# First score pass of a cross-attention kernel in two row halves of the array, with batch 0's beginning written out

## The edit

Three things are done at once.

- The first pass of batches 1 to 7 takes fewer terms and uses two row halves. An even head is multiplied over rows 0 to 63 (four terms, the products of hi and mid with each other), its odd neighbour over rows 64 to 111 (three terms) from tiles of their own, `q_odd` and `k_odd`, and the two matmuls are issued one after the other into two banks. A bank now holds one head and all 256 queries; a pair of banks is filled in one step where two steps filled one each. Batch 0 keeps its 96 rows but takes the new order.
- Six more DMAs for each of batches 1 to 7 fill `q_odd` and `k_odd`, on SyncE's queue. The order of terms in the six-term stack is another one.
- Iterations -3 and -2 are replaced by a function `begin` on TensorE, ScalarE and VectorE. The layer norm of batch 0 is applied by VectorE, its transposes, projections and splits work by halves in four banks that are still unused, and three of batch 0's six q stack DMAs go out on ScalarE's queue. The loads of the late weights come one iteration later, the slots of the tables are others, and the quantisation writes in place.

```diff
 STACK = CORE + 2
-Q_PARTS = (0, 0, 1, 0, 2, 1)
-K_PARTS = (0, 1, 0, 2, 0, 1)
+HALVES = True
+MAIN = 4
+ODD = 3
+ODD_ROW = 64
+Q_PARTS = (0, 0, 1, 1, 0, 2) if HALVES else (0, 0, 1, 0, 2, 1)
+K_PARTS = (0, 1, 0, 1, 2, 0) if HALVES else (0, 1, 0, 2, 0, 1)
 LIVE = 3
 RING = 2 * GROUP
...
+FIRST_AT = {"pool": {"stats1": 0, "ctx": 1}, "sp": {"k0": 0, "k1": 1, "k2": 3, "q0": 2}}
...
-    return usual | BEGIN[engine] if i < 0 else usual
+    return usual | BEGIN[engine] if i == -1 else usual | FIRST_AT.get(engine, {}) if i < -1 else usual
...
+        if HALVES:
+            q_odd, k_odd = (several(2, n, [ODD_ROW + ODD * HD, HEADS // 2, SEQ], BF16) for n in ("q_odd", "k_odd"))
...
+        first_banks = {"k": (ps_s[0][:, 0, :], ps_s[1][:, 0, :]), "q": (ps_s[2][:, 0, :], ps_t[1][:, 0, :])}
...
+        def term_rows(t):
+
+            if not HALVES:
+                return slice(t, CORE, TERMS)
+            return slice(t, MAIN * HD, MAIN) if t < MAIN else slice(MAIN * HD + t - MAIN, CORE, TERMS - MAIN)
...
-                    sp.dma_start(dst[b % LIVE][t:CORE:TERMS, :, :],
+                    sp.dma_start(dst[b % LIVE][term_rows(t), :, :],
                                  parts[name][b % 2][part][:]).then_inc(stacks_in[name][b % LIVE], 16)
+                    if HALVES and b > 0 and t < ODD:
+                        wait(sp, s_done, HEADS * (b - 1))
+                        sp.dma_start({"q": q_odd, "k": k_odd}[name][b % 2][ODD_ROW + t:ODD_ROW + ODD * HD:ODD, :, :],
+                                     parts[name][b % 2][part][:, SEQ:2 * SEQ]).then_inc(odd_in[name][b % 2], 16)
 
             def shift_rows(b, g):
-                sp.wait_ge(shift_made, TURNS * b + g + 1)
                 heads = slice(g * TURN, (g + 1) * TURN)
-                for row, part in ((CORE, shift_hi), (CORE + 1, shift_lo)):
+                for row, part, made in ((CORE, shift_hi, shift_hi_made), (CORE + 1, shift_lo, shift_made)):
+                    sp.wait_ge(made, TURNS * b + g + 1)
                     sp.dma_start(qst[b % LIVE][row:row + 1, heads, :], part[:, g, :]).then_inc(shift_in[g], 16)
 
...
-                        if step == at[f"q{part}"] and here(prep):
+                        if step == at[f"q{part}"] and here(prep) and (prep > 0 or part == 0):
...
+            def first_stack(part, made):
+
+                act.wait_ge(made["q"], DT)
+                for t in [t for t in range(TERMS) if Q_PARTS[t] == part]:
+                    act.dma_start(qst[0][term_rows(t), :, :], parts["q"][0][part][:]).then_inc(stacks_in["q"][0], 16)
+
+            def first_hi(name, bias, m):
+
+                act.wait_ge((first_filled, filled)[m][name], 1)
+                nc.scalar.activation(parts[name][0][0][:, m * SEQ:(m + 1) * SEQ], first_banks[name][m], ACT.Identity,
+                                     bias=bias[:, m:m + 1]).then_inc(hi0_made[name], 1)
+
+            def first_mid(name, m):
+
+                cols = slice(m * SEQ, (m + 1) * SEQ)
+                act.wait_ge(rest0_made[name], m + 1)
+                nc.scalar.activation(parts[name][0][1][:, cols], rest[name][:, cols], ACT.Copy).then_inc(mid0_made[name], 1)
+
+            def first_xnT(s, made):
+
+                act.wait_ge((xnT_first_turned, filled["xnT"])[s], 1)
+                done = nc.scalar.activation(xnT[:, :, s * P:(s + 1) * P],
+                                            ps_m[s][:, 0:DT * P].rearrange("p (d q) -> p d q", d=DT), ACT.Copy)
+                if made:
+                    done.then_inc(made, 1)
 
             def weight_head(name):
...
+            def begin():
+
+                act.wait_ge(wk_in, 32)
+                first_hi("k", bk_s, 0)
+                first_xnT(0, None)
+                first_xnT(1, xnT_made)
+                first_hi("k", bk_s, 1)
+                for m in range(DT):
+                    first_mid("k", m)
+                act.wait_ge(wq_in, 32)
+                for m in range(DT):
+                    first_hi("q", bq_s, m)
+                for m in range(DT):
+                    first_mid("q", m)
+                first_stack(1, mid0_made)
+                first_stack(2, lo0_made)
+                weight_head("k")
+                normalise_x(1)
+                context_head(1)
+                weight_head("v")
+                values(0)
+
...
+            def first_xn(s):
+
+                nc.vector.tensor_scalar(xn[:, s], x_s[:, 0, s], mv1[:, s, 0:1], rstd1[:, s:s + 1],
+                                        ALU.subtract, ALU.mult).then_inc(xn_made, 1)
+
+            def first_rest(name, bias, m):
+
+                cols = slice(m * SEQ, (m + 1) * SEQ)
+                dve.wait_ge(hi0_made[name], m + 1)
+                nc.vector.scalar_tensor_tensor(rest[name][:, cols], first_banks[name][m], bias[:, m:m + 1],
+                                               parts[name][0][0][:, cols], ALU.add, ALU.subtract).then_inc(rest0_made[name], 1)
+
+            def first_lo(name, m):
+
+                cols = slice(m * SEQ, (m + 1) * SEQ)
+                dve.wait_ge(mid0_made[name], m + 1)
+                nc.vector.tensor_tensor(parts[name][0][2][:, cols], rest[name][:, cols], parts[name][0][1][:, cols],
+                                        ALU.subtract).then_inc(lo0_made[name], 1)
 
...
-                nc.vector.tensor_reduce(negmax[:, h // TURN, h % TURN:h % TURN + 2, s], ps_s[n % S_BANKS][:], axis=AX.X,
-                                        op=ALU.max, negate=True).then_inc(s_read, 1)
+                to = negmax[:, t // TURN, t % TURN, :] if HALVES else negmax[:, h // TURN, h % TURN:h % TURN + 2, s]
+                nc.vector.tensor_reduce(to, ps_s[n % S_BANKS][:], axis=AX.X, op=ALU.max, negate=True).then_inc(s_read, 1)
...
+            def begin():
+
+                input_sums(0)
+                statistics(st1, mv1, st1_made, mv1_made, 0, (nmr1_made, 0))
+                dve.wait_ge(rstd1_made, 1)
+                dve.wait_ge(mv1_made, ST)
+                for s in range(ST):
+                    first_xn(s)
+                weight_parts("k", wk_s, wk_in, 32, None)
+                first_rest("k", bk_s, 0)
+                first_rest("k", bk_s, 1)
+                first_lo("k", 0)
+                dve.wait_ge(wq_in, 32)
+                first_rest("q", bq_s, 0)
+                first_lo("k", 1)
+                first_rest("q", bq_s, 1)
+                first_lo("q", 0)
+                first_lo("q", 1)
+                input_sums(1)
+                dve.wait_ge(xn_made, ST)
+                statistics(st1, mv1, st1_made, mv1_made, 1, (nmr1_made, 1))
+                context_cut(1)
+                weight_parts("v", wv_s, wv_in, 32, "k")
 
...
+            def scores_in_halves(b, t):
+
+                if t % 2:
+                    return
+                n = HEADS * b + t
+                wait(pe, s_read, n + 2 - S_BANKS)
+                if t == 0 and b > 0:
+                    pe.wait_ge(odd_in["q"][b % 2], ODD * 16 * ((b + 1) // 2))
+                    pe.wait_ge(odd_in["k"][b % 2], ODD * 16 * ((b + 1) // 2))
+                for s in range(ST):
+                    for j in range(2):
+                        if b == 0:
+                            rows, q_of, k_of, h = slice(0, CORE), qst[0], kst[0], t + j
+                        elif j == 0:
+                            rows, q_of, k_of, h = slice(0, MAIN * HD), qst[b % LIVE], kst[b % LIVE], t
+                        else:
+                            rows, q_of, k_of, h = slice(ODD_ROW, ODD_ROW + ODD * HD), q_odd[b % 2], k_odd[b % 2], t // 2
+                        last = nc.tensor.matmul(ps_s[(n + j) % S_BANKS][:, s, :], q_of[rows, h, s * P:(s + 1) * P],
+                                                k_of[rows, h, :], start=True, stop=True)
+                        if s == ST - 1:
+                            last.then_inc(s_done, 1)
 
...
+            def first_project(name, weights, source, m):
+
+                product(first_banks[name][m], [(weights[:, d, m * P:(m + 1) * P], source[:, d, :]) for d in range(DT)]
+                        ).then_inc((first_filled, filled)[m][name], 1)
+
+            def begin():
+
+                pe.wait_ge(ctx_in[0], 16)
+                pe.wait_ge(wk_in, 32)
+                first_project("k", wk_s, ctx_s[0], 0)
+                for s in range(ST):
+                    pe.wait_ge(xn_made, s + 1)
+                    turn_end(xn[:, s], ident, ps_m[s]).then_inc((xnT_first_turned, filled["xnT"])[s], 1)
+                first_project("k", wk_s, ctx_s[0], 1)
+                stay_fast(IDLE.get((-3, 0), 0))
+                pe.wait_ge(xnT_made, 1)
+                pe.wait_ge(wq_in, 32)
+                for m in range(DT):
+                    first_project("q", wq_s, xnT, m)
+                stay_fast(IDLE.get((-3, 1), 0))
+                pe.wait_ge(wv_in, 32)
+                values(0, 0)
+                stay_fast(IDLE.get((-3, 2), 0))
+                values(1, 0)
+                stay_fast(IDLE.get((-3, 3), 0))
```

(6 more changed lines are left out.)

## What the kernel has to compute

```python
x = x + xattn(_layernorm(x), ctx)
x = x + ffn(_layernorm(x))

# xattn(query, key = value = ctx); q, k, v split into 16 heads of 16
q = split_heads(query @ Wq + bq)
k = split_heads(key @ Wk + bk)
v = split_heads(value @ Wv + bv)
attn = jnp.einsum('bhqd,bhkd->bhqk', q, k) * 0.25
attn = jax.nn.softmax(attn, axis=-1)
x = jnp.einsum('bhqk,bhkd->bhqd', attn, v)
return merge_heads(x) @ Wo + bo

# ffn
scale = jnp.maximum(act_scale, 1e-05)
x_int = jnp.clip(jnp.round(x / scale), -127, 127)
return jnp.einsum('bsi,oi->bso', x_int * scale, ternary_weight - 1.0) + bias
```

## Where the time went without the edit

| | us |
|---|---|
| median of 3 runs | 211.57 (211.48 to 211.86) |
| the profiled execution's own time | 213.03 |
| its span in the profile | 210.0 |
| TensorE matmuls busy (PE) | 194.8 (93%) |
| VectorE busy (DVE) | 157.1 (75%) |
| ScalarE busy (ACT) | 131.4 (63%) |
| GpSimd busy (POOL) | 122.6 (58%) |
| mean share of the 16 DMA engines that the kernel's queue took | 34.3% |
| granted TensorE clock, mean | 0.992 |

### Its profile

One profiled execution on the slowest core, in us unless ns is written; L12 is line 12 of the kernel. 1 busy time (PEld: TensorE's weight loads), 2 busy tenths in 40 slices (PEclk: granted clock), 3 DMA queues, 4 the chain that ended last, 5 costly groups with the idle time before them and its releaser, 6 DMA issues.

```text
span 210.0 us, 4848 instructions
## 1 busy us (share of the span) xinstructions
PE 194.8 (93%) x1673; PEld 136.9 (65%) x1677; DVE 157.1 (75%) x355; ACT 131.4 (63%) x288; POOL 122.6 (58%) x166
## 2 busy tenths in 40 slices
PE   7999799889899999999999999999999998998692
PEld 2556466666477778678867877887775665554451
DVE  1367296997657977889788978888889998525674
ACT  2347220676686879687868786877776696693201
POOL 3722129988506896599559865986674053254441
PEclk9999999999999999999999999999999999999799
DMA  5934525407605720582075207521442001001011
GB/s 163 322 89 132 146 75 151 127 5 219 182 5 142 205 61 1 152 226 82 3 216 162 76 9 226 148 77 29 131 124 75 5 3 51 2 2 53 0 50 50
DMA packets 23639, 20.89 MB, mean 99 GB/s; under 512 B 3648, under 2 KB 23616, under 8 KB 23616
## 3 DMA queue, kind: packets, MB, share of 16 engines
q1 hardware_dynamic: 23616, 20.59, 34.3%
HBM read 5.77 MB, written 2.10 MB: 37 GB/s over the span
## 4 chain that ended last, share of the span: by engine, by line
PE 78%; DVE 9%; issue 4%; SPq 2%; ACT 2%; POOL 2%; DMA 1%; POOLq 0%; ACTq 0%
PE ps_m L927 21%; PE ps_m L1025 14%; PE ps_t L1011 14%; PE ps_s L996 13%; PE ps_t L909 7%; PE ps_m L1043 3%; PE ps_m L1035 3%; DVE negmax L736 3%; SPq L337 2%; DMA qst<-qp 1%; PE ps_m L1004 1%; DVE wf_s L798 1%; POOL xbo L466 1%; DVE bv_wide L860 1%; DVE z L769 1%
## 5 line engine op out<-in xcount | busy, mean ns | idle before, releaser
L736 DVE TENSOR_REDUCE negmax<-ps_s 128x2 f32<-128x512 f32 x128 | 84.0, 682 | 23.3 <-PE ps_s L996 22.6
L644 ACT ACTIVATE probs<-ps_t 128x512 f32<-128x512 f32 x128 | 73.6, 597 | 14.9 <-PE ps_t L1011 14.8
L996 PE MATMUL ps_s<-kst,qst 96*128 96x256 bf16 x256 | 48.5, 272 | 1.5 <-DMA qst<-qp 1.4
L1011 PE MATMUL ps_t<-qst,kst 98*128 98x256 bf16 x256 | 49.1, 274 | 0.7 <-ACT probs L644 0.5
L1025 PE MATMUL ps_m<-probs,vx 128*32 128x256 f32 x512 | 34.3, 385 | 0.9 <-DVE attn_bias L847 0.5
L1011 PEld LDWEIGHTS ps_t<-qst,kst 98*128 98x128 bf16 x256 | 21.1, 97 | 19.7 <-ACT probs L644 8.6
L996 PEld LDWEIGHTS ps_s<-kst,qst 96*128 96x128 bf16 x256 | 24.7, 97 | 7.1 <-issue 1.8
L909 PE MATMUL ps_t<-zero 128*128 128x512 bf16 x97 | 26.2, 408 | 1.4 <-POOL zero L383 1.3
L1025 PEld LDWEIGHTS ps_m<-probs,vx 128*32 128x32 f32 x512 | 13.4, 109 | 13.0 <-issue 3.8
L577 ACT ACTIVATE oT<-ps_m 128x256 f32<-128x256 f32 x32 | 12.2, 382 | 15.3 <-PE ps_m L1025 15.3
L429 POOL TENSOR_TENSOR kp<-kf,kp 128x512 bf16<-128x512 f32 x7 | 9.8, 1404 | 17.8 <-DVE kp L723 17.8
(11 more groups left out here) (140 smaller groups left out, 345.9 us busy)
## 6 DMA issues: line engine op xcount, KB each, us to landing
kst<-kp SPq DMA_DIRECT2D x48, 128.0 KB, 2.5
qst<-qp SPq DMA_DIRECT2D x48, 128.0 KB, 2.4
x_s<-in_x SPq DMA_DIRECT2D x8, 256.0 KB, 3.0
ctx_s<-in_ctxT SPq DMA_DIRECT2D x8, 256.0 KB, 3.3
out<-x_s SPq DMA_DIRECT2D x7, 256.0 KB, 2.4
wk_s<-in_wk SPq DMA_DIRECT2D x1, 256.0 KB, 3.4
wq_s<-in_wq SPq DMA_DIRECT2D x1, 256.0 KB, 3.6
wv_s<-in_wv SPq DMA_DIRECT2D x1, 256.0 KB, 3.4
```

The lines of the kernel that those rows point to most:

```text
L644: nc.scalar.activation(probs[:, s % RING, :], ps_t[s % 2][:].rearrange("p k q -> p (k q)"), ACT.Exp, scale=SCALE).then_inc(exp_done, 1)
L736: nc.vector.tensor_reduce(negmax[:, h // TURN, h % TURN:h % TURN + 2, s], ps_s[n % S_BANKS][:], axis=AX.X, op=ALU.max, negate=True).then_i ...
L996: last = nc.tensor.matmul(ps_s[n % S_BANKS][:, j, :], qst[b % LIVE][0:CORE, h, s * P:(s + 1) * P], kst[b % LIVE][0:CORE, h, :], start=True ...
L1011: last = nc.tensor.matmul(ps_t[h % 2][:, k, :], kst[b % LIVE][0:STACK, h, k * P:(k + 1) * P], qst[b % LIVE][0:STACK, h, :], start=True, st ...
```

## Timing with the edit

Run time went up by 2.0%.

The kernel became slower: a median of 216.0 us (215.01 to 216.38, 3 runs) against 211.57 us (211.48 to 211.86). The ratio is 1.0197, with a 95% interval from 1.0141 to 1.0252. The profiled execution took 216.0 us, its span is 214.2 us.

What follows compares the result with a forecast made beforehand. The prediction took TensorE to bound the middle. From 211.57 us it subtracted 8.5 us for the middle, after new waits, and 2.8 us for the beginning, with the end unchanged: 200.3 us, range 196.5 to 207.0 us.

Steps and rivals of the forecast that it cites:

- TensorE bounds the middle: Middle of the kernel: TensorE is busy for 19.98 of 20 us at full clock, VectorE for 17.22, ScalarE for 15.23.
- Two row halves run side by side: First score pass: each pair of matmuls shares its 0.11 us, taking 1.75 us from each of seven periods, 12.2 us at most.
- The new waits: Middle: TensorE sometimes waits for a maximum as paired banks leave less slack, 0.4 to 0.6 us per batch, leaving 8.5 us gain.
- Six more DMA issues per batch still fit: SyncE's queue: six more issues of about 0.6 us add 3.6 us per batch, which still fits.
- The beginning gains 2.8 us: Start: three issues on another queue give 1.8 us, earlier layer norm and projection by halves about 1 us.
- The strongest case for a slower kernel: Halves don't overlap; paired banks and late row DMAs add 0.7 us in seven batches: 213.7 us; chance of slower 0.07.

## Afterwards

### Why the prediction was wrong

The forecast was 200.3 us, in a range from 196.5 to 207.0 us, with a chance of 0.91 of faster. The kernel took 216.0 us against 211.57 us. The main cause is that the part meant to be cheaper got hardly cheaper for TensorE, 24 ns in a group of four matmuls in place of 220, while the placement that came with it added 0.52 us per batch in which TensorE waits for PSUM banks that VectorE still has to read. With two banks reassigned, and nothing else changed, the kernel took 212.8 us, beside 211.36 us for the kernel before on the same chip.

- **TensorE bounds the middle: right.** It was busy for 19.98 of 20 us before, and the new waits went into the period, 20.4 to 20.9 us.
- **Two row halves run side by side and halve the 0.44 us of four matmuls, 1.75 us per batch: this step failed.** The two of a pair start 3 ns apart, so the array is shared. With both heads in rows 0 to 63, which can't share, the kernel took 225.2 us, and the four took 0.22 us longer. What the forecast left out is the change of the rows in use. The start after the second pass's last matmul comes after 203 ns and not 109, and the start after the last pair after 200 ns, so 94 and about 90 ns are lost per group of four, eight times per batch. 220 ns won become 24. At both changes the next matmul's weight load starts only 2 to 5 ns ahead of it, in place of some 110 ns. The narrow products with the values, from which I took that halves are free to enter, pay too: the second pass after them starts 312 ns after the last one, where their own groups of four follow after 196 ns, and in groups of 16 that weighs little. The Trainium skill has it in TensorEngine Tiling (Array Packing), Key Properties: "Mode switching requires drain". The trace agrees, with 94 ns in and about 90 ns out. The Trainium skill's TensorEngine Tiling (Array Packing), Theoretical Speedup, gives up to 2x for a contraction of 64 rows or fewer; a group here gained 440 / 416 = 1.06x. With 96 rows for both heads in the same paired order the kernel took 216.1 us, the same as after.
- **The new waits, 0.4 to 0.6 us per batch, for a maximum with less slack in the banks: the size was right, the reason wrong.** TensorE waited for a maximum in one of the five batches from 60 to 160 us, and in every batch for two reads of VectorE. The transposes of xn and the second transposed maximum share bank 1 now, and VectorE comes to its read (`shift_lo`) only behind a 0.68 us maximum: 605 ns between two matmuls where 310 are usual. q's projection waits for VectorE's normalisation in bank 2: 523 ns in place of 109. That is 0.30 + 0.41 = 0.71 us. The second of the two is not all new. The kernel before had 295 ns there, a wait of 0.19 us, so 0.52 us are new. With the halves, pairs and extra DMAs all taken out, the kernel took 216.36 us and still waited 0.17 and 0.34 us there, so the slots and banks bring waits by themselves; with the two banks reassigned that one took 214.03 us.
- **Sum of a period.** By start times the two score passes take 6.95 us of a steady period, and took 7.27 before with the wait of 0.19 us in it: 0.13 us won, in place of 1.75. With 0.52 us of new waits and some 0.12 us spread over the other matmuls a steady period is 0.51 us longer. The first two are 0.72 and 0.94 us longer, the last two 0.81 and 0.16: 4.17 us over all seven.
- **Six more DMA issues per batch still fit: right only in the new order.** No matmul of the middle waited for a DMA after the change. With the halves put alone into the kernel before, in its old order, the rows with the maximum stood behind the longer queue, TensorE waited 6.0 us for them from 60 to 160 us, and the kernel took 224.9 us. So the change needed another order of slots, and the order and banks that it got brought the waits above.
- **The beginning gains 2.8 us: this step failed too.** The last DMA of the q stack lands at 20.88 us in place of 23.92, and the first scores start at 22.68 us in place of 24.06. But VectorE's order put batch 1's cast and sums ahead of the first maximum, which starts at 24.38 us, before at 24.47, and the first matmul of the second pass at 38.45, before at 38.46. Then, in batch 0's iteration, TensorE stood still for 1.18 us until a maximum and for 0.90 us until `shift_lo`, and the granted clock fell from 2.4 to 1.2 GHz from 44.4 to 47.8 us. Batch 0's first product with the values came 1.53 us late. With the two banks reassigned the clock stayed up there and it came at 47.22 us, 0.73 us earlier than before the change.
- **The strongest case for a slower kernel, 213.7 us, was priced for the wrong reason:** matmuls of the two halves that don't overlap. They do; entering and leaving takes the gain back.

What stays open is the last 0.7% of the kernel with the banks reassigned. Its steady period is 20.60 us, against 20.40 before. A wait of 0.44 us per batch for ScalarE's copy of k in bank 0 is in it, and no run took that away.

### What to carry to other kernels

Before splitting the array for matmuls that are short of rows, count how many go through before the array is used whole again: here a group of four won 0.21 us and paid 0.18 us for the two changes, so longer runs of one kind should gain more, which no run here tried. Look also at what follows: where it waits for nothing, a product with the values starts 199 to 203 ns after a matmul of either kind, so ahead of it the way out cost nothing more. When a change of one piece needs all slots and banks placed anew, time the new placement with the old piece as well, and look for reads of another engine that free a bank just ahead of a matmul. And an engine whose work fits into the period can still be the bound through the order of its queue, as SyncE's issues showed.

### What the runs showed of the hardware

- Changing between matmuls of 98 or 128 rows and of 64 or 48 rows costs TensorE about 94 ns going in and 90 ns coming out at the full clock, whether or not both halves are in use. Where the first matmul of the values' or the output's projection comes next, 199 to 200 ns pass on the way out, in place of 25 to 28. Matmuls in the two halves start 3 to 4 ns apart, and pairs follow each other after 115 to 117 ns.
- Two idle gaps of 1.18 and 0.90 us on TensorE stood ahead of 3.4 us at the lower clock. In the kernel with the two banks reassigned the first gap stayed, at 1.17 us, the second was gone, and there was no such drop.
- SyncE issues these DMAs at one per 0.64 us (0.60 us and 0.04 us between), so 25 in a batch are 16 of its 20.4 us, and what stands last in the queue is late by all that stands before it.
